# Mixer of a Macaron block: five elementwise products move from GpSimd to VectorE, and the two halves of h are handled apart

## The chip, the cores and the metric

One core of a Trainium2 chip runs the whole program. The time is device microseconds from start to end of the program, as the median of several runs. The profile is of one execution.

## The reference, cut to what matters

The input x has 8 rows of 1024 tokens with 128 features. Three blocks follow each other: half a routed FFN (8 experts, each takes its best 1024 of the 8192 tokens), the mixer block, and half a routed FFN again. The change is in the mixer block:

```python
def _mixer(x, ...):
    z, xBC, dt_raw = split(x @ in_proj_w.T)
    u, Bm, Cm = split(silu(conv_b + sum(xBC_shifted[k] * conv_w[:, k] for k in range(4))))
    Bm, Cm = Bm / (norm(Bm) + EPS), Cm / (norm(Cm) + EPS)
    dt, A = softplus(dt_raw + dt_bias), exp(A_log)
    # scan over tokens, 4 heads x 64 x 16 states
    S = 1.0 / (1.0 + dt_t ** 2 * A)
    w = S * (w - dt_t * A * ys + dt_t * Bu)
    ys = ys + dt_t * w
    o = einsum('bhdn,bn->bhd', ys, C_t)
    return ((o + D * u) * silu(z)) @ out_proj_w.T

x = x + _layernorm_mixer_block(x)          # the block, on a = layernorm(x):
h = a + _mixer(rmsnorm(a) * norm1_w, ...)
hn = rmsnorm(h) * norm2_w
block = h + (silu(hn @ gate_w.T) * (hn @ up_w.T)) @ down_w.T
```

The scan is a rotation with damping per state, so the kernel writes it as products with an amplitude (the decay) and sines and cosines of a summed phase: X waves stand for what the output reads, Y waves for what the input writes.

## The kernel before, in words

The mixer works on one row (1024 tokens) at a time; every large tile is 128 partitions by 1024 values in float32 (`P` = 128, `SEQ` = 1024, `ST` = 8 tiles of 128 tokens). All engines have their order written out by hand and wait for each other on counting semaphores (`on(engine, name, count)`).

After a fill (`dve_fill`, `act_fill`, `pe_fill`, `pool_fill`, `sp_fill`) come eight turns. A turn finishes one row, `back` (0 to 7 in turn 0 to 7), and prepares later ones: `pre` is the row that is normalized (layernorm, `xs` its rmsnorm scaling), `conv` the row whose convolution runs. Rows are handled in pairs for the waves, with both rows in one tile: an even turn (0, 2, 4) starts pair `A` (dt, phase, decay, norms of B and C), the odd turn after it (1, 3, 5) finishes it as `B` (the X and Y waves). Turns 6 and 7 have no pair, turn 7 no convolution either.

In a turn, PE transposes u and Y of the row, makes scores and chunk states, the z projections, y and the carried states (L1639), then the out projection (L1649); VectorE multiplies with silu(z) (`dve_yz`, L985), adds a to make h (`dve_h`, L992), and in halves of 512 tokens ACT squares h, VectorE sums, ACT takes the root (`act_h`, L1321), VectorE scales to `hs` (L1005). PE transposes hs (`pe_hT`, L1656) into the PSUM tile psD, ACT copies it to `hnT` with the norm weight (`act_hnT`, L1325). Then gate and up matmuls (`pe_glu`, L1669, three parts of columns in each half), silu on ACT (`act_gate`, L1333), the gate product on VectorE (`dve_gu`, L1013), the down projection (L1676), and the sum with x + h (`dve_out`, L1019). Between the gate products VectorE's list has the three taps of the convolution's second half (`dve_tap`, L940); ACT makes the first tap (`act_tap`, L1273) ahead of the first gate.

GpSimd's list in the mixer, with VectorE beside it: the square of theta in the fill, `xs` (L1796), the decay difference (L1800), the amplitude decay * dt * B (`pool_amp`, L1805), the two Y products (`pool_y`, L1811), and x + h (`pool_hx`, L1817), which waits for the gate products and for the layernorm rows of the turn before (`dve_norm_o`, L1040). ACT's function tables are loaded by hand; in a turn the one for silu is loaded ahead of both hnT copies (L1400). SP issues the copies between tiles and the loads and stores, in the order of `sp_turn`: the next Y, kmid, X, raw rows, the pair's X and Y, then stores and the next row.

Of the kernel before, what the change touches and what calls it, by code (L numbers as in the profile page):

```python
# [21 lines left out]
ALU = mybir.AluOpType  # L22
# [3 lines left out]
P = 128  # L26
# [8 lines left out]
START = 1  # L35
# [649 lines left out]
def mixer(nc, tag, x, out, normed, logits, c):  # L685
# [9 lines left out]
    with ExitStack() as ctx:  # L695
# [101 lines left out]
        def dve_rstd(dve, ch, b):  # L797
            mv, sd, rstd, ratio, shift = of(b)
            on(dve, "sd_ready", b + 1)
            if b == 2:  # L800
                on(dve, "a_ready", 4)
            elif b > 3:
                on(dve, "a_ready", 4 * b)
            if b > 2:
                on(dve, "xs_ready", b if b > 3 else 3)
            ch.link(dve, dve.reciprocal(rstd[:], sd[:]))
            dve.scalar_tensor_tensor(shift[:], mv[:, :, 0], -1.0, rstd[:, 0:ST], ALU.mult, ALU.mult).then_inc(S["rstd_ready"], 1)
            dve.tensor_tensor(ratio[:], sd[:, 0:ST], rstd[:, ST:2 * ST], ALU.mult).then_inc(S["ratio_ready"], 1)
# [21 lines left out]
            dve.tensor_copy(bc_raw[:, b * 2 * ST:(b + 1) * 2 * ST, :], psD[:, b * BANK:b * BANK + ST * HROWS].rearrange("p (g n) -> p g n", n=STATES)) \  # L830
               .then_inc(S["bc_read"], 1)

        def dve_dy(dve):
            on(dve, "kmid_ready", 1)
            dve.tensor_tensor(decay[:], cum[:], decay[:], ALU.subtract).then_inc(S["dy_ready"], 1)

        def dve_raw(dve, q, ps=psF):
# [34 lines left out]
        def dve_turns(dve, ch, q):  # L872
            on(dve, "summed", q + 1)
            tv = by_chunk(turn[:])
            ch.link(dve, dve.tensor_scalar(whole[:], tv[:, :, CH - 1], -0.5 / np.pi, None, ALU.mult))
            ch.link(dve, dve.tensor_scalar(whole_r[:], whole[:], MAGIC, None, ALU.add))
            ch.link(dve, dve.scalar_tensor_tensor(frac[:], whole_r[:], MAGIC, whole[:], ALU.subtract, ALU.subtract))
            ch.link(dve, dve.tensor_tensor_scan(base[:, 1:NCH], c["one"].to_broadcast([P, NCH - 1]),
                                                frac[:, 0:NCH - 1], 0.0, ALU.mult, ALU.add))
            dve.scalar_tensor_tensor(tv, tv, -0.5 / np.pi, bc(base[:], 2, [P, NCH, CH]), ALU.mult, ALU.subtract) \  # L880
               .then_inc(S["turn_ready"], 1)

        def dve_wave_X(dve, ch, q):

# [162 lines left out]
        def dve_fill(dve, ch):  # L1047
            dve_moments(dve, ch, 0)
            dve_moments(dve, ch, 1)
            dve_rstd(dve, ch, 0)  # L1050
            dve_xs(dve, ch, 0)
            dve_rstd(dve, ch, 1)
            dve_xs(dve, ch, 1)
            dve_moments(dve, ch, 2)
            dve_moments(dve, ch, 3)
            dve_raw(dve, 0, psC)
            dve_dt(dve, ch, 0)
            dve_under(dve, 0)
            dve_bc(dve, 0)
            dve_over(dve, 0)  # L1060
            dve_decay(dve, ch, 0)
            dve_bc(dve, 1)
            dve_dy(dve)
            dve_phase(dve, ch, 0)
            dve_norms(dve, ch, 0)
            dve_turns(dve, ch, 0)
            dve_rstd(dve, ch, 2)
            dve_bcn(dve, ch, 0)
            dve_rstd(dve, ch, 3)
            dve_wave_Y(dve, ch, 0)  # L1070
            dve_bd(dve, 0, psB)
            dve_cx(dve, 0, psD)
            dve_wave_X(dve, ch, 0)
            dve_conv(dve, 0, 0, psC)
            dve_x(dve, 0)
            dve_conv(dve, 1, 0, psF)
            dve_xs3(dve)
            dve_moments(dve, ch, 4)
# [11 lines left out]
        def dve_even(dve, ch, pre, conv, A, back):  # L1090
# [14 lines left out]
            if A is not None:  # L1105
                dve_over(dve, A)
                dve_decay(dve, ch, A)
            dve_back_norm(dve, ch, back)
            if pre is not None:
                dve_rstd(dve, ch, pre)  # L1110
# [28 lines left out]
        def dve_odd(dve, ch, pre, conv, B, back):  # L1139
            dve_utok(dve, back)  # L1140
            dve_moments_o(dve, ch, back - 1)
            if B is not None:
                dve_bd(dve, B)
            dve_mask(dve, back)
            if B is not None:
                dve_cx(dve, B)
            dve_inc(dve, back)
            dve_state(dve, back)
            if B is not None:
                dve_wave_X(dve, ch, B)  # L1150
# [24 lines left out]
            dve_out(dve, back)
            dve_logits(dve, back - 1)
# [167 lines left out]
        def act_fill(act, ch):  # L1344
# [27 lines left out]
            act.preload_act_table_set("silu_and_others")  # L1372
            act_tap(act, 1, 0)
            act_wave(act, YP, "wY_ready", "fY_ready", -1.0, 0)
            for quarter in range(2):
                act_a(act, quarter, 3)
            act_xnT(act, 2, psB)
            act_wave(act, XP, "wX_ready", "fX_ready", 1.0, 0)
            act_silu(act, 0, 0)
            for quarter in range(2, 4):  # L1380
                act_a(act, quarter, 3)
            act_silu(act, 1, 0)
            act_xnT(act, 3)
            for quarter in range(2):
# [2 lines left out]
        def act_back_norm(act, A, pre, back):  # L1387
# [9 lines left out]
            if A is not None:  # L1397
                act_bc(act, 2 * A)
            act_h(act, 1, back)
            act.preload_act_table_set("silu_and_others")  # L1400
            act_hnT(act, 0, back)
            act_hnT(act, 1, back)

        def act_even(act, ch, pre, conv, A, back):
# [309 lines left out]

        def pe_end(pe, pre, A, back):
            pe_hT(pe, 0, back)
            pe_hT(pe, 1, back)
            pe_glu(pe, 0, 0, back)
            pe_glu(pe, 0, 1, back)
            pe_glu(pe, 0, 2, back)  # L1720
            pe_glu(pe, 1, 0, back)
# [73 lines left out]
            on(pool, "bcT_done", b - b % 2)  # L1795
            pool.tensor_tensor(xs[:], a[b % A_RING][:], bc(ratio[:], 2, [P, ST, P]), ALU.mult).then_inc(S["xs_ready"], 1)  # L1796

        def pool_decay(pool, q):
            on(pool, "kmid_ready", q + 1)
            pool.tensor_tensor(decay[:], cum[:], decay[:], ALU.subtract).then_inc(S["dy_ready"], 1)  # L1800

        def pool_amp(pool, q):
            on(pool, "bd_ready", q + 1)
            on(pool, "decay_ready", q + 1)
            pool.tensor_tensor(decay[:], decay[:], dt[:], ALU.mult).then_inc(S["amp_ready"], 1)  # L1805

        def pool_y(pool, q):
            on(pool, "wY_ready", q + 1)
            on(pool, "amp_ready", q + 1)
            for part in range(2):  # L1810
                pool.tensor_tensor(YP[part][:], YP[part][:], decay[:], ALU.mult).then_inc(S["YP_ready"], 1)  # L1811

        def pool_hx(pool, b):
            pool.wait_ge(x_loaded[b % 2], START + (b // 2) * 16 + 16)
            on(pool, "gu_ready", 6 * b + 6)
            on(pool, "on_ready", b)
            pool.tensor_tensor(xin[b % 2][:], xin[b % 2][:], h[:], ALU.add).then_inc(S["hx_ready"], 1)  # L1817

        def pool_fill(pool):
            pool_square(pool)  # L1820
            pool_xs(pool, 2)
            pool_amp(pool, 0)
            pool_y(pool, 0)

        def pool_even(pool, pre, A, back):
            if A is not None:
                pool_decay(pool, A)
            if pre is not None:
                pool_xs(pool, pre)
            pool_hx(pool, back)  # L1830

        def pool_odd(pool, pre, B, back):
            if B is not None:
                pool_amp(pool, B)
                pool_y(pool, B)
            if pre is not None:
                pool_xs(pool, pre)
            pool_hx(pool, back)

# [80 lines left out]
        with nc.Block() as block:  # L1922
# [55 lines left out]
            @block.gpsimd  # L1978
            def _(pool):
                pool.memset(X4[:].rearrange("p t h s -> p (t h s)"), 0.0).then_inc(S["zeroed"], 1)  # L1980
                pool_fill(pool)
                turns(lambda pre, conv, A, back: pool_even(pool, pre, A, back), lambda pre, conv, B, back: pool_odd(pool, pre, B, back))

# [138 lines left out]
```

## Time and profile before

| | |
|---|---|
| median of 3 runs | 1300.84 us (1299.84 to 1301.78) |
| the profiled execution | 1297.05 us, its span 1294.9 us |
| granted clock of TensorE, mean | 0.871 |
| busy: PE, DVE, ACT, POOL | 938.2, 705.1, 511.9, 427.5 us |
| the mixer's stretch of the span | about 376 to 990 us |

The names of engines are those of the profile: PE is TensorE, PEld its weight loads, DVE VectorE, ACT ScalarE, POOL GpSimd, SP SyncE. Busy time is over the whole span; POOL's is mostly the indirect transfers of the two FFNs.

### The profile page before, as it was taken

What the parts mean: (1) busy time and instruction counts of PE and PEld (TensorE: products, weight loads), DVE (VectorE), ACT (ScalarE), POOL (GpSimd) and SP (SyncE); (2) the same over time, 40 slices, a digit from 0 to 9 for tenths busy, and PEclk for the clock granted to TensorE, in tenths of its full rate; (3) what the DMA queues carried; (4) which work ended last, traced back from release to release, by engine and by line L of the source; (5) the groups of instructions that cost most, each with busy time, mean ns of one, the idle gap of its engine ahead of it and who ended that gap; (6) DMA issues with size and microseconds to landing.
All of it is one profiled execution on the core that took longest, in us unless ns stands there. A gap on an engine that the chain in (4) does not pass through costs nothing. (4 is left out here: it accounts for less than half of the span.)

```text
span 1294.9 us, 24781 instructions
## 1 busy us (share of the span) xinstructions
PE 938.2 (72%) x10256; PEld 704.4 (54%) x10256; DVE 705.1 (54%) x1555; ACT 511.9 (40%) x741; POOL 427.5 (33%) x295
## 2 busy tenths in 40 slices
PE   4833797778705289788988998888783439797864
PEld 3833565555503266666675757565653436575643
DVE  6466623331147877967896779655344673432210
ACT  1232132222228486657665756443422412222221
POOL 0000578888721201020102010200000006788885
PEclk9999998889857599999998899989885557988987
DMA  7360233333350111040212111212002012433342
GB/s 202 104 138 1 63 57 65 71 57 63 36 122 1 33 30 29 13 98 19 49 37 66 35 36 35 66 35 50 19 12 47 1 37 41 74 59 63 56 63 26
DMA packets 106445, 68.21 MB, mean 53 GB/s; under 512 B 26145, under 2 KB 101025, under 8 KB 106273
## 3 DMA queue, kind: packets, MB, share of 16 engines
q1 hardware_dynamic: 59072, 44.63, 13.1%
q0 software_dynamic: 22528, 17.32, 10.5%
q10 hardware_dynamic: 24736, 4.72, 2.0%
q8 instruction: 80, 1.31, 0.4%
q14 instruction: 29, 0.23, 0.1%
HBM read 36.62 MB, written 25.69 MB: 48 GB/s over the span
## 5 line engine op out<-in xcount | busy, mean ns | idle before, releaser
L544 POOL DMA_INDIRECT f_e_rows<-normed,f_e_idx x128 | 142.9, 1116 | 183.4 <-DVE f_e_idx L508 145.0
L586 ACT ACTIVATE f_e_hid<-f_e_psH,f_e_we 128x512 f32<-128x512 f32 x128 | 88.0, 687 | 226.9 <-PE f_e_psH L618 224.6
L516 DVE TENSOR_TENSOR f_e_res<-f_e_psO,f_e_we 128x512 f32<-128x512 f32 x32 | 22.1, 692 | 262.4 <-PE f_e_psO L628 262.4
L628 PE MATMUL f_e_psO<-f_e_we,f_e_hid 128*128 128x128 f32 x1024 | 137.8, 300 | 5.4 <-ACT f_e_hid L586 5.3
L618 PE MATMUL f_e_psH<-f_e_rowsT,f_e_we 128*128 128x512 f32 x256 | 138.9, 676 | 1.4 <-ACT f_e_rowsT L579 1.3
L628 PEld LDWEIGHTS f_e_psO<-f_e_we,f_e_hid 128*128 128x128 f32 x1024 | 134.4, 215 | 9.9 <-ACT f_e_hid L586 9.9
L557 POOL DMA_INDIRECT out<-f_e_res,f_e_idx x64 | 104.7, 1635 | 27.8 <-issue 19.0
L557 POOL DMA_INDIRECT x<-f_e_res,f_e_idx x64 | 103.9, 1623 | 27.4 <-issue 18.3
L618 PEld LDWEIGHTS f_e_psH<-f_e_rowsT,f_e_we 128*128 128x128 f32 x256 | 49.2, 212 | 67.9 <-ACT f_e_hid L586 42.5
L597 PE MATMUL f_e_psL<-f_e_ids,f_e_hot 128*128 128x16 bf16 x1024 | 66.7, 207 | 20.2 <-DVE f_e_hot L501 20.2
L1817 POOL TENSOR_TENSOR m_xin<-m_xin,m_h 128x1024 f32<-128x1024 f32 x8 | 19.4, 2425 | 181.5 <-DVE m_inc L1040 181.5
L597 PEld LDWEIGHTS f_e_psL<-f_e_ids,f_e_hot 128*128 128x128 bf16 x1024 | 66.1, 166 | 21.6 <-issue 21.1
L607 PE MATMUL f_e_psT<-c_ident,f_e_rows 128*128 128x128 f32 x128 | 24.4, 322 | 68.5 <-DMA f_e_rows<-normed,f_e_idx 68.4
L501 DVE TENSOR_TENSOR f_e_hot<-f_iota_wide,f_slot_row 128x2048 bf16<-128x2048 bf16 x64 | 73.9, 1216 | 0.0
L607 PEld LDWEIGHTS f_e_psT<-c_ident,f_e_rows 128*128 128x128 f32 x128 | 16.9, 161 | 90.2 <-DMA f_e_rows<-normed,f_e_idx 84.4
L1639 PE MATMUL m_ps<-m_X,m_shared 128*64 128x64 f32 x992 | 64.2, 293 | 2.0 <-DVE m_shared L967 1.4
L1639 PEld LDWEIGHTS m_ps<-m_X,m_shared 128*64 128x64 f32 x992 | 62.8, 222 | 2.8 <-DVE m_shared L967 1.7
L940 DVE SCALAR_TENSOR_TENSOR m_u<-m_psF,c_vec,m_u 128x1023 f32<-128x1023 f32 (+2 forms) x45 | 57.4, 1275 | 4.3 <-ACT m_u L1273 2.6
L579 ACT COPY f_e_rowsT<-f_e_psT 128x512 f32<-128x512 f32 x32 | 18.7, 583 | 101.2 <-PE f_e_psT L607 101.2
L420 PE MATMUL f_t_tot<-f_t_cnt_v,c_same_expert 128*128 128x3 f32 x60 | 17.6, 364 | 47.0 <-DVE f_t_reach L335 47.0
L1676 PEld LDWEIGHTS m_psB<-c_w_down,m_shared 128*128 128x128 f32 (+1 forms) x384 | 43.5, 191 | 9.1 <-DVE m_shared L1013 9.1
L1676 PE MATMUL m_psB<-c_w_down,m_shared 128*128 128x128 f32 (+1 forms) x384 | 45.0, 276 | 4.5 <-DVE m_shared L1013 4.2
(316 smaller groups left out, 1908.8 us busy)
## 6 DMA issues: line engine op xcount, KB each, us to landing
f_e_we<-in_expert_w SPq DMA_DIRECT2D x16, 578.0 KB, 3.9
f_r_xs<-in_x SPq DMA_DIRECT2D x8, 512.0 KB, 6.3
normed<-f_r_xn ACTq DMA_DIRECT2D x8, 512.0 KB, 4.4
m_a<-x SPq DMA_DIRECT2D x8, 512.0 KB, 4.8
m_xin<-x SPq DMA_DIRECT2D x8, 512.0 KB, 5.2
m_Y<-m_YP SPq DMA_DIRECT2D x16, 256.0 KB, 3.7
m_X<-m_XP SPq DMA_DIRECT2D x64, 64.0 KB, 2.5
out<-m_xin SPq DMA_DIRECT2D x8, 512.0 KB, 3.2
```

The source lines that it names most:

```text
L501: dve.tensor_tensor(hot[:, n], iota_wide[:], bc(at_e[:, n * HOT_T:(n + 1) * HOT_T], 1, T4), ALU.is_equal) \
L516: dve.tensor_tensor(res[k][:], psO[u % 2][:].rearrange("p (c d) -> p c d", d=P), bc(we[e % 2][:, B2_AT:EXPERT_ROW], 1, [P, UCOLS, P]), ALU ...
L544: pool.indirect_dma_start(rows[k][:, n, :], None, normed[:, :], bass.IndirectOffsetOnAxis(idx[:, e, at:at + 1], 0)).then_inc(gathered[k], 16)
L557: pool.indirect_dma_start(out[:, :], bass.IndirectOffsetOnAxis(idx[:, e, at:at + 1], 0), res[k][:, n, :], None, compute_op=ALU.add).then_i ...
L586: act.activation(hid[k][:, f, :], psH[f % 2][:], ACT.Gelu_apprx_tanh, bias=we[e % 2][:, B1_AT + f:B1_AT + f + 1]).then_inc(hid_ready, 1)
L597: last = pe.matmul(psL_bank[:, 0:2 * COLS], hot[:, n, :, q], ids[e % 2][:, t].rearrange("p a c -> p (a c)"), start=(t == 0), stop=(t == TI ...
L607: last = pe.transpose(psT[u % 2][:, n * P:(n + 1) * P], rows[k][:, n, 0:P], c["ident"])
L618: pe.matmul(psH[f % 2][:], we[e % 2][:, f * P:(f + 1) * P], rowsT[u % 2][:], start=True, stop=True) \
L628: last = pe.matmul(psO[u % 2][:, n * P:(n + 1) * P], hid[u % 2][:, f, n * P:(n + 1) * P], we[e % 2][:, W2_AT + f * P:W2_AT + (f + 1) * P], ...
L940: dve.scalar_tensor_tensor(o[:, tap:], ps[:, 0:SEQ - tap], col(w), o[:, tap:], ALU.mult, ALU.add).then_inc(S["step_ready"], 1)
L1639: last = pe.matmul(scn[r][q:q + DHEAD, t * PAIRS * CH:(t + 1) * PAIRS * CH], carried[:, :, chunk], X4[:, t, head:HEADS:2, CH * r:CH * (r + ...
L1676: last = pe.matmul(psB[:, tile(t)], gu[0:size, f * SEQ + t * P:f * SEQ + (t + 1) * P], c["w_down"][0:size, tile(f)], start=(f == 0), stop= ...
```

## The change

Four kinds of product leave GpSimd's turns for VectorE: the decay difference (in even turns behind the decay scan), xs (behind the last gate product), the amplitude (behind the X products) and the two Y products (behind the first gate product), and x + h (behind the last gate product); counted by line they are five. In the fill, amplitude and Y go ahead of the X products and both convolutions, and VectorE's rstd of row 3 no longer waits for xs of row 2. GpSimd keeps the square and xs of row 2. In every turn PE takes the first gate and up matmuls between the transposes of the two halves of h, and ACT copies hnT of half 0 ahead of the table load. In the fill ACT takes the copy of row 2, one quarter of row 3 and the X wave earlier.

```diff
         def dve_rstd(dve, ch, b):
...
-            if b > 2:
-                on(dve, "xs_ready", b if b > 3 else 3)
+            if b == 2:
+                on(dve, "xs_ready", 1)
+            elif b > 3:
+                on(dve, "xs_ready", b)
...
+        def dve_xs_usual(dve, b):
+            on(dve, "a_ready", 4 * b + 4)
+            on(dve, "ratio_ready", b + 1)
+            on(dve, "xT_done", b)
+            on(dve, "bcT_done", b - b % 2)
+            dve.tensor_tensor(xs[:], a[b % A_RING][:], bc(of(b)[3], 2, [P, ST, P]), ALU.mult).then_inc(S["xs_ready"], 1)
+
+        def dve_hx(dve, b):
+            dve.wait_ge(x_loaded[b % 2], START + (b // 2) * 16 + 16)
+            on(dve, "h_ready", 2 * b + 2)
+            dve.tensor_tensor(xin[b % 2][:], xin[b % 2][:], h[:], ALU.add).then_inc(S["hx_ready"], 1)
+
+        def dve_dy(dve, q):
+            on(dve, "kmid_ready", q + 1)
             dve.tensor_tensor(decay[:], cum[:], decay[:], ALU.subtract).then_inc(S["dy_ready"], 1)
...
+        def dve_amp(dve, ch, q):
+            on(dve, "bd_ready", q + 1)
+            on(dve, "decay_ready", q + 1)
+            dve.tensor_tensor(decay[:], decay[:], dt[:], ALU.mult).then_inc(S["amp_ready"], 1)
+
+        def dve_y(dve, q):
+            on(dve, "wY_ready", q + 1)
+            on(dve, "amp_ready", q + 1)
+            for part in range(2):
+                dve.tensor_tensor(YP[part][:], YP[part][:], decay[:], ALU.mult).then_inc(S["YP_ready"], 1)
...
             dve_wave_X(dve, ch, 0)
+            dve_amp(dve, ch, 0)
+            dve_y(dve, 0)
+            dve_x(dve, 0)
             dve_conv(dve, 0, 0, psC)
-            dve_x(dve, 0)
             dve_conv(dve, 1, 0, psF)
... (dve_even)
                 dve_decay(dve, ch, A)
+                dve_dy(dve, A)
             dve_back_norm(dve, ch, back)
...
             dve_gu(dve, 1, 2, back)
+            dve_hx(dve, back)
             if back:
                 dve_norm_o(dve, ch, back - 1)
+            if pre is not None:
+                dve_xs_usual(dve, pre)
... (dve_odd)
                 dve_x(dve, B)
+                dve_amp(dve, ch, B)
             dve_gu(dve, 0, 0, back)
+            if B is not None:
+                dve_y(dve, B)
             if conv is not None:
                 dve_tap(dve, 1, 1, conv)
...
             dve_gu(dve, 1, 2, back)
+            dve_hx(dve, back)
+            if pre is not None:
+                dve_xs_usual(dve, pre)
             dve_norm_o(dve, ch, back - 1)
... (act_fill)
             act_wave(act, YP, "wY_ready", "fY_ready", -1.0, 0)
-            for quarter in range(2):
+            act_xnT(act, 2, psB)
+            act_a(act, 0, 3)
+            act_wave(act, XP, "wX_ready", "fX_ready", 1.0, 0)
+            for quarter in range(1, 4):
                 act_a(act, quarter, 3)
-            act_xnT(act, 2, psB)
-            act_wave(act, XP, "wX_ready", "fX_ready", 1.0, 0)
             act_silu(act, 0, 0)
-            for quarter in range(2, 4):
-                act_a(act, quarter, 3)
             act_silu(act, 1, 0)
... (act_back_norm)
             act_h(act, 1, back)
+            act_hnT(act, 0, back)
             act.preload_act_table_set("silu_and_others")
-            act_hnT(act, 0, back)
             act_hnT(act, 1, back)
... (pe_end)
             pe_hT(pe, 0, back)
+            pe_glu(pe, 0, 0, back)
             pe_hT(pe, 1, back)
-            pe_glu(pe, 0, 0, back)
             pe_glu(pe, 0, 1, back)
...
-        def pool_decay(pool, q):
-        def pool_amp(pool, q):
-        def pool_y(pool, q):
-        def pool_hx(pool, b):
...
         def pool_fill(pool):
             pool_square(pool)
             pool_xs(pool, 2)
-            pool_amp(pool, 0)
-            pool_y(pool, 0)
-        def pool_even(pool, pre, A, back):
-        def pool_odd(pool, pre, B, back):
...
                 pool_fill(pool)
-                turns(lambda pre, conv, A, back: pool_even(pool, pre, A, back), lambda pre, conv, B, back: pool_odd(pool, pre, B, back))
```

## Rows read from the trace of the kernel before

**Rows 1.** Stretches of the span: us, then PE, PEld, DVE, ACT, POOL busy, PEclk, DMA.

```profile
376.00:990.00 614.00, 490.22 (x7424) 355.21 (x7424) 433.12 (x824) 344.44 (x423) 67.92 (x30) 0.89 0.18 42
683.00:689.00 6.00, 6.00 (x33) 5.76 (x33) 2.30 (x4) 3.14 (x7) 4.68 (x2) 0.64 0.01 3
```

**Rows 2.** POOL's groups of instructions: busy us, mean ns, idle before.

```profile
L1817 POOL TENSOR_TENSOR m_xin<-m_xin,m_h 128x1024 f32<-128x1024 f32 x8 | 19.4, 2425 | 181.5 <-DVE m_inc L1040 181.5
```

**Rows 3.** Timeline of DVE in the fill: start, duration, instruction, [idle before].

```profile
421.89 0.25 DVE L806 RECIPROCAL c_iota<-c_iota 128x16 f32<-128x16 f32 x1 [3.38 <-POOL m_xs L1796]
...
422.34 1.22 DVE L896 SCALAR_TENSOR_TENSOR m_phase<-m_phase,m_theta 128x1024 f32<-128x1024 f32 x1
...
428.98 1.94 DVE L887 TENSOR_SCALAR m_XP<-m_theta 128x1024 f32<-128x1024 f32 x1
430.96 3.25 DVE L888 SCALAR_TENSOR_TENSOR m_XP<-m_XP,m_theta 128x1024 f32<-128x1024 f32 x1
...
447.61 1.21 DVE L826 TENSOR_TENSOR m_xs<-m_a,c_iota 128x1024 f32<-128x1024 f32 x1
```

**Rows 4.** Timeline of POOL in the fill.

```profile
419.89 1.90 POOL L1796 TENSOR_TENSOR m_xs<-m_a,m_moments 128x1024 f32<-128x1024 f32 x1 [18.95 <-ACT m_a L1195]
```

**Rows 5.** Timeline of DVE in turn 3.

```profile
658.77 3.17 DVE L977 TENSOR_TENSOR m_shared<-m_shared,m_skip 128x1024 f32<-128x1024 f32 x1
...
662.99 2.04 DVE L959 COPY m_inc<-m_ps 128x512 f32<-128x512 f32 x2
...
692.67 2.35 DVE L932 TENSOR_TENSOR m_XP<-m_XP,m_cum 128x1024 f32<-128x1024 f32 x2
695.38 0.69 DVE L1013 TENSOR_TENSOR m_shared<-m_sg,m_ps 128x512 f32<-128x512 f32 x1 [0.36 <-ACT m_sg L1333]
...
697.18 0.68 DVE L1013 TENSOR_TENSOR m_shared<-m_sg,m_ps 128x512 f32<-128x512 f32 x1
```

**Rows 6.** Timeline of ACT in turn 3.

```profile
662.12 2.01 ACT L1311 COPY m_inc<-m_ps 128x512 f32<-128x512 f32 x2 [2.03 <-PE m_ps L1601]
...
691.21 1.28 ACT L1400 ACT_TABLE_LOAD   x1
692.50 1.27 ACT L1325 ACTIVATE m_hnT<-m_ps,c_vec 128x512 f32<-128x512 f32 x2
...
694.75 0.60 ACT L1333 ACTIVATE m_sg<-m_ps 128x512 f32<-128x512 f32 x1
```

**Rows 7.** Timeline of PE in turn 3.

```profile
682.37 6.18 PE L1649 MATMUL m_psB<-c_w_out,m_inc 128*128 128x128 f32 x32 [3.31 <-DVE m_inc L985]
...
692.37 0.66 PE L1656 MATMUL m_ps<-c_ident,m_hs 128*128 128x128 f32 x4 [1.39 <-DVE m_hs L1005]
693.24 1.12 PE L1669 MATMUL m_ps<-m_hnT,c_w_gate 128*128 128x512 f32 x2 [0.22 <-ACT m_hnT L1325]
694.21 1.02 PE L1669 MATMUL m_ps<-m_hnT,c_w_up 128*128 128x512 f32 x2
```

**Rows 8.** Timelines of PE, ACT and DVE in turn 0.

```profile
482.94 2.48 DVE L985 TENSOR_TENSOR m_inc<-m_zs,m_ps 128x512 f32<-128x512 f32 x4 [1.45 <-ACT m_zs L1287]
...
492.17 1.04 PE L1656 MATMUL m_ps<-c_ident,m_hs 128*128 128x128 f32 x8
492.81 1.27 ACT L1325 ACTIVATE m_hnT<-m_ps,c_vec 128x512 f32<-128x512 f32 x2 [0.55 <-PE m_ps L1656]
495.96 1.26 DVE L940 SCALAR_TENSOR_TENSOR m_u<-m_psF,c_vec,m_u 128x1023 f32<-128x1023 f32 x1
508.80 5.62 PE L1676 MATMUL m_psB<-c_w_down,m_shared 128*128 128x128 f32 x48
514.94 1.22 DVE L1019 TENSOR_TENSOR m_xin<-m_xin,m_psB 128x1024 f32<-128x1024 f32 x1 [3.70 <-POOL m_xin L1817]
```

**Rows 9.** Timeline of DVE in turns 1 and 3, two waits for PE.

```profile
561.67 0.69 DVE L1013 TENSOR_TENSOR m_shared<-m_sg,m_ps 128x512 f32<-128x512 f32 x1 [1.68 <-PE m_ps L1669]
...
710.39 1.22 DVE L1019 TENSOR_TENSOR m_xin<-m_xin,m_psB 128x1024 f32<-128x1024 f32 x1 [3.49 <-PE m_psB L1676]
```

More of the change, by code:

```diff
@@ L831, in dve_bc @@
                .then_inc(S["bc_read"], 1)
-        def dve_dy(dve):
-            on(dve, "kmid_ready", 1)
+        def dve_xs_usual(dve, b):
[10 more added lines that the diff above has]
+            on(dve, "kmid_ready", q + 1)
             dve.tensor_tensor(decay[:], cum[:], decay[:], ALU.subtract).then_inc(S["dy_ready"], 1)
@@ L1062, in dve_fill @@
             dve_bc(dve, 1)
-            dve_dy(dve)
+            dve_dy(dve, 0)
             dve_phase(dve, ch, 0)
@@ L1796, in pool_xs @@
             pool.tensor_tensor(xs[:], a[b % A_RING][:], bc(ratio[:], 2, [P, ST, P]), ALU.mult).then_inc(S["xs_ready"], 1)
-        def pool_decay(pool, q):
-            on(pool, "kmid_ready", q + 1)
-            pool.tensor_tensor(decay[:], cum[:], decay[:], ALU.subtract).then_inc(S["dy_ready"], 1)
-        def pool_amp(pool, q):
-            on(pool, "bd_ready", q + 1)
-            on(pool, "decay_ready", q + 1)
-            pool.tensor_tensor(decay[:], decay[:], dt[:], ALU.mult).then_inc(S["amp_ready"], 1)
-        def pool_y(pool, q):
[L1808 to L1811, printed above, removed]
-        def pool_hx(pool, b):
[L1814 to L1817, printed above, removed]
         def pool_fill(pool):
@@ L1821, in pool_fill @@
             pool_xs(pool, 2)
-            pool_amp(pool, 0)
-            pool_y(pool, 0)
-        def pool_even(pool, pre, A, back):
[L1826 to L1830, printed above, removed]
-        def pool_odd(pool, pre, B, back):
[L1833 to L1838, printed above, removed]
         rows_of = lambda dram, b: dram[:, b:b + 1, :, :].rearrange("p o t d -> p (o t) d")
```

## Prediction

> **What bounds the kernel now.** I call the eight turns of the mixer turn 0 to turn 7, by the batch row that finishes in them; turns 0, 2, 4 also start a pair of rows (dt, phase, norms), turns 1, 3, 5 finish one (X and Y waves). The first view is the table of stretches: the mixer takes 614 of the 1294.9 us, and in it PE is busy 490, VectorE 433, ScalarE 344 and GpSimd 68 us [rows 1]. No engine is full, so the order within a turn decides; the profile's chain of waits covers only the last FFN, and I followed each turn through the timelines of DVE, ACT and PE. A turn alternates between two limits: VectorE, where its queue shows no idle time (waves, the stretch from the second half of hs to the gate products), and PE, where VectorE waits (carried states, down projection, transposes of the next row). VectorE waits for GpSimd at three places only: once in the fill, and at the row's sum in turns 0 and 2.
>
> The second view is GpSimd's groups: a sum h + x takes 2.4 us there [rows 2], and VectorE does a like one in 1.21, or 2.35 for two in a row [rows 5]. So 27 moved instructions (3 decay differences, 4 amplitudes, 8 Y products, 4 xs, 8 sums h + x) bring some 27 x 1.17 = 32 us to VectorE. Where each lands decides its price.
>
> The third view is DVE's timeline next to GpSimd's. While GpSimd multiplies, a VectorE instruction with two SBUF inputs stretches: 3.25 us twice in the fill, against 1.22 for a like one [rows 3]; and L977 of turn 3 takes 3.17 [rows 5], as if held for 1.95. The Trainium skill, SBUF — State Buffer, section "SBUF: two separate sides", calls this an exclusive lock on a shared port pair, held for a whole instruction, the other side blocking fully; the trace agrees (3.25 - 1.22 = 2.03, most of one GpSimd product). By that rule alone the change is a gain, since every stall goes; that is the first rival below.
>
> **The change, part by part.**
>
> *Fill.* rstd of row 3 now doesn't wait for GpSimd's xs of row 2: it stood idle 3.38 us [rows 3]. But the Y wave that then starts at some 419.0 meets that xs, from 419.89 for 1.90 us [rows 4], so I count 1.5 of the 3.4 (bounds: 0.75 if VectorE waits out the product and what follows it, 3.4 if it isn't held at all). From the Y wave's first instruction to L887 stand 6.64 us without idle [rows 3], kept. L887, L888 and L889 lose their stalls: 1.94 + 3.25 + 3.25 become about 0.7 + 1.2 + 1.2, a gain of 5.3. Amplitude and two Y products come in: 3 x 1.13 = 3.4 lost. X products wait for the sine of X on ACT, but amplitude and Y cover that, as the first convolution did before. xs of row 3, before at 447.61 [rows 3], comes 1.5 + 5.3 - 3.4 = 3.4 earlier. PE's transposes of row 3 and all of turn 0 follow it. I take -3.4, bounds -2.7 and -5.3.
>
> *Turns 1, 3, 5: amplitude and Y.* Turn 3 before: X products end at 692.67 + 2.35 = 695.02, the first gate product starts at 695.38 after a short wait for the gate's silu, and then tap, gate product, tap, gate product follow every 1.79 us with no idle [rows 5]. Amplitude (1.13) goes in ahead of the first gate product and Y (2.27) directly behind it, in a queue that is full until the third tap; the later gate products are a ping-pong with ACT, each waiting for the one before, so nothing absorbs it. Work hidden before under PE and ACT is now on the path to the down projection, and down starts the tail that PE sets. So Y costs 2.3 in full. Amplitude alone would cost 1.13 - 0.36.
>
> *All turns: the halves of h.* PE now does the transposes of half 0, then the first gate and up matmuls, then half 1. ACT's list is: sd of half 1, hnT of half 0, table load, hnT of half 1, the tap copy, first gate silu. That silu stands behind hnT of half 1, which waits for transposes that stand behind four matmuls. In turn 3: sd has ended when the load starts at 691.21; hnT 0 now comes first, one of the two in 1.27, and ends at 691.85, the load of 1.28 at 693.15 [rows 6]; gate and up take PE from 691.9 to 693.6 (0.43 a matmul, from a gate pair of 0.97 start to start and the next pair's 0.86); then half 1, whose hs was there at 692.32, 0.66 [rows 7], is done at 694.3; hnT 1 at 694.95, tap copy at 696.05, silu at 696.6. Before, silu ended at 695.35 [rows 6]. So the first gate product starts 1.2 later, which covers amplitude. Together: +1.2 + 2.3 = 3.5 in such a turn, 3.65 in turn 5.
>
> Turn 3 gets 0.9 back: L977's stall goes, and L959 followed it at 662.99 without waiting [rows 5]; of the 1.95 only 0.9 counts, for ACT's copy of the same state, free to go as soon as PE had made it, started at 662.12 [rows 6]. In turns 1 and 5 VectorE waited for PE there anyway: nothing. Turn 1's first gate product waited 1.68 for PE [rows 9] at its gate and up matmuls; I take +2.4 (bounds 1.7, all of the wait used, and 3.5, none). Sum of the three: 2.4 + 2.6 + 3.65 = 8.6.
>
> *Turns 0, 2, 4: the halves again.* Here the two halves' transposes ran together, 8 in 1.04 us, hnT of both followed, and the table load was already over [rows 8]. Now in turn 0 hnT 0 ends 493.45, the load 494.7, PE's four matmuls 495.2, half 1 at 495.8, hnT 1 at 496.4, tap copy at 497.6: the tap that VectorE began at 495.96 [rows 8] begins at 497.6, 1.6 late, and gate products and down with it. In turn 4 VectorE has no rstd ahead, so 2.1. The tail gives part back: in turn 0 the row's sum waited 3.70 us for GpSimd and started at 514.94, though down had ended at 508.80 + 5.62 = 514.42 [rows 8]; now VectorE has h + x done before down ends. So turn 0 costs 1.2; turn 2, alike with a shorter wait, 0.8; turn 4 was waiting for PE and pays 2.1. Sum 4.1. The decay difference costs nothing: VectorE waits right behind it in all three turns, 1.45 us for silu of z in turn 0 [rows 8], much the same in the others (cover gone: 1.13 each).
>
> *h + x and xs in turns 1, 3, 5.* 2.3 us ahead of norm_o, hidden: the row's sum waits 3.49 for down in turn 3 [rows 9], as in turn 5; in turn 1, with moments behind it too, 1.1 stick out, ahead of a longer wait for PE's logits. SP's stores and loads behind norm_o start 2 us later, with a turn to spare; its copies of Y stand behind eight copies of X and are read in the next turn, so Y from VectorE comes in time. Turns 6 and 7: h + x is hidden likewise; the halves cost 1.3 and 0.8 by the same steps.
>
> Sum: -3.4 + 8.6 + 4.1 + 1.3 + 0.8 = +11.4 us. The profiled execution took 1297.05 (span 1294.9 and 2.15 around it), so 1308.4; the median of the runs is 1300.84, 3.8 above it, so I forecast **1312**. 2.6 us (0.2%) is about what can be told from no change.
>
> **The rivals.**
>
> *The stalls win (faster).* One mechanism: VectorE's stalls under GpSimd's products go (fill, up to 5.3 net; L977 in turns 1, 3, 5, 1.1 to 2.0 each, 5 us), and the added products fall into waits of VectorE. 1300.84 - 10.3 = 1290.5. It needs 2.3 us of idle VectorE between first and fourth gate product of turns 1, 3, 5; the rows show none [rows 5]. Chance 0.13.
>
> *Nothing to be seen.* PE's stretches hide the shifts: the tail from down on is PE's, so only what delays down counts; if the half order were neutral (hnT 1 not late), the turns would cost 3 x (0.8 + 2.3) - 0.9 - 1.3 = 7 and the fill return 5.3: 1302.5. Chance 0.09.
>
> *PE's clock falls more often.* After waits the granted clock falls: in 683 to 689 us it was 0.64 in the mean, so partly at 1.2 GHz instead of 2.4 [rows 1], and the out projection took 6.18 there, after PE had waited 3.31 [rows 7]; 6 x (1 - 0.64) is 2.2 us lost. The new order adds idle PE of 1.6 us in each even turn; a fall like that in four turns more adds 8 to 9: over 1320. If turn 3's earlier start keeps it warm, 2.3 less. Chance of over 1320: 0.06.
>
> **How the numbers follow.** Forecast 0.72, with its own range of 1304 to 1320 (fill 0.7 up and 1.9 down, turn 1 0.7 to 1.1, clock 5 to 8). The range must take in the nothing case: 1300 to 1320 leaves out most of the first rival and the clock's tail. Faster 0.13, same 0.09, slower 0.78.
>
> **What the profile after would show.** VectorE's xs of row 3 some 3.4 us earlier, no 3.25 in the fill; in turn 3, first gate product about 1.2 later after the X products than amplitude needs, two Y products of 1.21 behind it and no idle; hnT of half 1 behind the gate matmuls in every turn; down in turn 5 3.6 us later after its hs; no wait for GpSimd at the row's sum. I am wrong if the silu of the first gate isn't late, if the taps behind Y start without delay, or if clock drops differ by more than a few us.

## The result and the profile after

The changed kernel takes 1306.43 us (median of 12 runs, 1301.74 to 1312.13); the kernel before, on the same chip, 1299.97 (12 runs, 1297.76 to 1301.78). The ratio is 1.0052, with an interval of 1.0036 to 1.0067: slower by 6.5 us, 4.7 to 8.7. The forecast had +11.4. The profiled execution took 1307.61 us (span 1305.4), 10.6 above that of before.

First, where the work went: PE's, VectorE's, ScalarE's and GpSimd's totals on the page of the kernel after, then the stretch of [rows 1] (us, PE, PEld, DVE, ACT, POOL, PEclk, DMA).

```profile
PE 940.6 (72%) x10256; PEld 704.8 (54%) x10256; DVE 725.8 (56%) x1582; ACT 511.8 (39%) x741; POOL 365.2 (28%) x268
```

```profile
376.00:990.00 614.00, 484.30 (x7400) 347.96 (x7400) 452.80 (x845) 344.09 (x426) 5.20 (x3) 0.91 0.18 42
```

27 instructions went from GpSimd to VectorE, which is busy 20 us longer in the mixer: the forecast's 32 us of products, less some 11 us of stalls beside GpSimd that are gone. PE is busy 6 us less in the same window (for 24 fewer matmuls in it) and its mean granted clock stands at 0.91 against 0.89. The forecast's sum had no term for that last pair; it comes back below.

The fill on DVE, kernel after (start, duration, instruction, [idle before]):

```profile
420.58 1.22 DVE L921 SCALAR_TENSOR_TENSOR m_phase<-m_phase,m_theta 128x1024 f32<-128x1024 f32 x1
421.83 2.27 DVE L922 TENSOR_SCALAR m_YP<-m_phase 128x1024 f32<-128x1024 f32 x1
...
428.80 0.68 DVE L912 TENSOR_SCALAR m_XP<-m_theta 128x1024 f32<-128x1024 f32 x1
429.52 1.23 DVE L913 SCALAR_TENSOR_TENSOR m_XP<-m_XP,m_theta 128x1024 f32<-128x1024 f32 x1
430.78 1.23 DVE L914 SCALAR_TENSOR_TENSOR m_XP<-m_XP 128x1024 f32<-128x1024 f32 x1
431.92 1.22 DVE L900 TENSOR_TENSOR m_decay<-m_decay,m_dt 128x1024 f32<-128x1024 f32 x1
433.24 2.36 DVE L906 TENSOR_TENSOR m_YP<-m_YP,m_decay 128x1024 f32<-128x1024 f32 x2
...
445.92 1.22 DVE L828 TENSOR_TENSOR m_xs<-m_a,c_iota 128x1024 f32<-128x1024 f32 x1
```

And GpSimd's one product there:

```profile
421.60 1.95 POOL L1832 TENSOR_TENSOR m_xs<-m_a,m_moments 128x1024 f32<-128x1024 f32 x1 [18.95 <-ACT m_a L1232]
```

The wait of 3.38 and the stalls of 1.94, 3.25 and 3.25 of [rows 3] are gone, the amplitude (L900) and Y (L906) stand in their place, and L922 is held: 2.27, where L912, a like one, takes 0.68 a little later. The Trainium skill, SBUF — State Buffer, section "SBUF: two separate sides", says the loser of the shared port pair blocks fully. The trace agrees: GpSimd's product ends at 423.55, and 0.55 later L922 is done.

Turn 3 on DVE, ACT and PE, kernel after, to be read against [rows 5], [rows 6], [rows 7] and [rows 9]:

```profile
659.59 1.22 DVE L1002 TENSOR_TENSOR m_shared<-m_shared,m_skip 128x1024 f32<-128x1024 f32 x1
...
664.23 1.08 DVE L984 COPY m_inc<-m_ps 128x512 f32<-128x512 f32 x1 [1.67 <-PE m_ps L1637]
...
693.17 2.35 DVE L957 TENSOR_TENSOR m_XP<-m_XP,m_cum 128x1024 f32<-128x1024 f32 x2
695.44 1.22 DVE L900 TENSOR_TENSOR m_decay<-m_decay,m_dt 128x1024 f32<-128x1024 f32 x1
697.08 0.69 DVE L1038 TENSOR_TENSOR m_shared<-m_sg,m_ps 128x512 f32<-128x512 f32 x1 [0.42 <-ACT m_sg L1370]
697.69 2.35 DVE L906 TENSOR_TENSOR m_YP<-m_YP,m_decay 128x1024 f32<-128x1024 f32 x2
699.96 1.28 DVE L965 SCALAR_TENSOR_TENSOR m_u<-m_psF,c_vec,m_u 128x1023 f32<-128x1023 f32 x1
701.15 0.68 DVE L1038 TENSOR_TENSOR m_shared<-m_sg,m_ps 128x512 f32<-128x512 f32 x1
...
714.02 1.22 DVE L1044 TENSOR_TENSOR m_xin<-m_xin,m_psB 128x1024 f32<-128x1024 f32 x1 [1.23 <-PE m_psB L1712]
```

```profile
691.60 0.67 ACT L1362 ACTIVATE m_hnT<-m_ps,c_vec 128x512 f32<-128x512 f32 x1
692.28 1.28 ACT L1437 ACT_TABLE_LOAD   x1
694.78 0.69 ACT L1362 ACTIVATE m_hnT<-m_ps,c_vec 128x512 f32<-128x512 f32 x1 [1.21 <-PE m_ps L1692]
695.36 1.20 ACT L1310 ACTIVATE m_u<-m_psF,c_vec 128x1024 f32<-128x1024 f32 x1
696.45 0.59 ACT L1370 ACTIVATE m_sg<-m_ps 128x512 f32<-128x512 f32 x1
```

```profile
692.32 1.12 PE L1705 MATMUL m_ps<-m_hnT,c_w_gate 128*128 128x512 f32 x2 [0.84 <-ACT m_hnT L1362]
693.28 1.02 PE L1705 MATMUL m_ps<-m_hnT,c_w_up 128*128 128x512 f32 x2
694.14 0.60 PE L1692 MATMUL m_ps<-c_ident,m_hs 128*128 128x128 f32 x4
694.58 1.02 PE L1705 MATMUL m_psB<-m_hnT,c_w_gate 128*128 128x512 f32 x2
697.10 1.12 PE L1705 MATMUL m_ps<-m_hnT,c_w_up 128*128 128x512 f32 x2 [1.50 <-ACT m_sg L1370]
```

PE does half 0's gate and up before half 1's transposes; ACT therefore waits 1.21 with hnT of half 1 (L1362) at the head of its queue, and the silu of the first gate stands behind that. VectorE makes the amplitude in the meantime and still waits 0.42. From the end of the X products to the first gate product it is 697.08 - (693.17 + 2.35) = 1.56 us, where [rows 5] give 0.36: 1.2 later, the figure of the forecast. Y follows, 2.27 from start to start, and nothing in front of the tap or the next gate product absorbs it. h + x and xs lie under PE's down projection: the row's sum (L1044) still waits 1.23 for PE, where [rows 9] had 3.49.

Turn 0 on DVE, kernel after:

```profile
496.68 1.28 DVE L965 SCALAR_TENSOR_TENSOR m_u<-m_psF,c_vec,m_u 128x1023 f32<-128x1023 f32 x1 [1.79 <-ACT m_u L1310]
...
515.29 1.22 DVE L1044 TENSOR_TENSOR m_xin<-m_xin,m_psB 128x1024 f32<-128x1024 f32 x1 [1.39 <-PE m_psB L1712]
```

The first tap waits 1.79 for ACT; in [rows 8] it had no wait. The sum, which waited 3.70 for GpSimd there, now waits for PE.

### The profile page after: what moved, and what is told of

Read it like the earlier page. It is cut to its first block and busy times, and to the rows that moved or that the text cites. A ratio compares the mean times of both kernels' runs of the same rounds, so it can differ in the third digit from the quotient of the medians.

```text
span 1305.4 us, 24780 instructions
## 1 busy us (share of the span) xinstructions
PE 940.6 (72%) x10256; PEld 704.8 (54%) x10256; DVE 725.8 (56%) x1582; ACT 511.8 (39%) x741; POOL 365.2 (28%) x268
## 3 DMA queue, kind: packets, MB, share of 16 engines
q10 hardware_dynamic: 24736, 4.72, 2.0%
## 5 line engine op out<-in xcount | busy, mean ns | idle before, releaser
L392 POOL COPY f_iota_wide<-c_iota_bf 128x2048 bf16<-128x2048 bf16 x2 | 3.8, 1891 | 615.1 <-SPq L307 577.3
L557 POOL DMA_INDIRECT out<-f_e_res,f_e_idx x64 | 104.6, 1634 | 27.9 <-issue 21.6
L965 DVE SCALAR_TENSOR_TENSOR m_u<-m_psF,c_vec,m_u 128x1023 f32<-128x1023 f32 (+2 forms) x45 | 57.5, 1277 | 11.4 <-ACT m_u L1310 9.6
```

Of the source, the lines that this page charges most:

```text
L557: pool.indirect_dma_start(out[:, :], bass.IndirectOffsetOnAxis(idx[:, e, at:at + 1], 0), res[k][:, n, :], None, compute_op=ALU.add).then_i ...
L965: dve.scalar_tensor_tensor(o[:, tap:], ps[:, 0:SEQ - tap], col(w), o[:, tap:], ALU.mult, ALU.add).then_inc(S["step_ready"], 1)
```

## The experiments

For all of them I cut each of the eight turns into five stretches and added up each stretch over the turns (DVE's timeline): *front* (from the copy of u, L949 before, to the product with silu(z)), *out* (from there to the end of hs), *gap* (end of hs to the first gate product), *gates* (start of the first to start of the sixth gate product), *tail* (from there to the next turn's copy of u). VectorE and ACT mostly set gap and gates, PE most of the rest. PE sets a gap too where its gate matmuls run at the low clock: turn 1's took 4.39 us in the first execution of before (granted clock 0.61) and 3.07 in the second (1.00). Before: front 236.3, out 79.0, gap 33.6, gates 75.0, tail 99.3. After: 234.3, 77.4, 44.2, 80.3, 97.7.

**The change with the halves as they were.** All moved products stay on VectorE; PE and ACT get their old order back.

```
 def pe_end:          hT(0); hT(1); glu(0,0); ...
 def act_back_norm:   table load; hnT(0); hnT(1)
```

> The changed kernel with the order of before at the halves of h, on PE and on ACT; all moved products stay on VectorE. Theory (the first gate silu stands behind hnT of half 1, which stands behind four matmuls): the 1.2 to 2.3 us that each turn lost ahead of the first gate product come back, some 9 us in all (amplitude keeps 0.7 of it in turns 1, 3, 5), so about 1297 us, ratio to before 0.996 to 0.999. Rival (the moved products carry the loss, the order of the halves is neutral): within 2 us of the changed kernel, ratio 1.004 to 1.007.

Measured 1299.80 us (12 runs) against 1298.56 (33 runs), ratio 1.0007, 0.9983 to 1.0030, where 0.996 to 0.999 was expected. In its profile the gap is back at 33.9. Turn 3's silu ends before the amplitude does, so the gate product no longer waits for it:

```profile
695.50 0.60 ACT L1370 ACTIVATE m_sg<-m_ps 128x512 f32<-128x512 f32 x1
```

```profile
696.83 0.68 DVE L1038 TENSOR_TENSOR m_shared<-m_sg,m_ps 128x512 f32<-128x512 f32 x1
...
708.85 0.68 DVE L1038 TENSOR_TENSOR m_shared<-m_sg,m_psB 96x512 f32<-96x512 f32 x1 [2.30 <-PE m_psB L1705]
```

So the order of the halves carries most of the loss; the moved products, with the fill's gain, come out at nothing that can be told from zero, not at the gain that I expected. The last row shows why a single profile misleads: in turns 3 and 5 of this execution PE's gate matmuls ran at a low granted clock (0.54 in turn 3, 2.02 us for a pair instead of 1.02), and gates stands at 83.9 for it.

**The halves alone**, on the kernel before:

```
 def pe_end:          hT(0); glu(0,0); hT(1); ...
 def act_back_norm:   hnT(0); table load; hnT(1)
```

> The kernel before with only the new order at the halves of h, on PE and on ACT. Theory: 1.9 us more in turns 0, 2, 2.3 in turn 4, 1.2 in the others, some 10 to 11 us, ratio 1.007 to 1.009. Rival (neutral order): ratio 0.999 to 1.001. Second rival (the earlier first gate matmuls help): under 0.998.

Measured 1306.52 us (10 runs) against 1298.56, ratio 1.0062, 1.0035 to 1.0089: slower as expected, but by 8.0 us instead of 10 to 11 (which the interval still holds), with the gap at 41.8 (+8.2) and gates unchanged at 75.2. In turn 3 ACT shows the order that does it, hnT behind a wait for PE and the silu behind hnT:

```profile
698.63 0.69 ACT L1325 ACTIVATE m_hnT<-m_ps,c_vec 128x512 f32<-128x512 f32 x1 [1.21 <-PE m_ps L1656]
699.21 1.20 ACT L1273 ACTIVATE m_u<-m_psF,c_vec 128x1024 f32<-128x1024 f32 x1
700.30 0.59 ACT L1333 ACTIVATE m_sg<-m_ps 128x512 f32<-128x512 f32 x1
```

**PE's new order, but the silu first.** The changed kernel, with hnT of half 1 moved behind the first gate's silu on ACT.

```
 def act_back_norm:   hnT(0); table load
 def act_even, act_odd: ... gate silu(0,0); hnT(1); ...
```

> The changed kernel, but ACT takes hnT of half 1 behind the first gate silu; PE as in the changed kernel. Theory: the tap copy and the silu no longer wait for the transposes of half 1, 1.8 us earlier in turns 0, 2, 4, 6, 7, 0.4 in turns 1, 3, 5 (VectorE's amplitude is then the later one), 10 us in all, so about 1296 us, ratio to before 0.995 to 0.998. Rival (what is lost is PE's time between the halves, not ACT's order): as the changed kernel, 1.004 to 1.007.

Measured 1298.04 us (12 runs) against 1298.56, ratio 0.9999, 0.9978 to 1.0021. The gap falls to 31.4, below that of before, so it is ACT's list, not PE's order, that makes the silu late. In turn 3 nothing waits any more:

```profile
689.44 1.21 ACT L1310 ACTIVATE m_u<-m_psF,c_vec 128x1024 f32<-128x1024 f32 x1
690.55 0.59 ACT L1370 ACTIVATE m_sg<-m_ps 128x512 f32<-128x512 f32 x1
691.02 0.69 ACT L1362 ACTIVATE m_hnT<-m_ps,c_vec 128x512 f32<-128x512 f32 x1
```

The gap is 12.9 us shorter than in the changed kernel, but the ratio only 0.53% lower, some 6.9 us. The gain that I expected (0.995 to 0.998) was not there in full: half of what the gap gave was lost elsewhere.

**Y of turns 1, 3, 5 back on GpSimd**, the rest of the change kept.

```
 def dve_odd:   - dve_y(dve, B)
 GpSimd, odd turns: + wait wY_ready, amp_ready; Y products
```

> The changed kernel, but the two Y products of turns 1, 3, 5 are GpSimd's again. Theory (Y lies whole on the path between first and fourth gate product, and GpSimd's Y meets only VectorE instructions that read PSUM): 1.9 us less in each of three turns, 5.7 in all, 1300 to 1301 us, ratio to before 0.999 to 1.002. Rival (VectorE is held up by GpSimd's Y by as much as it saves): as the changed kernel, 1.004 to 1.007.

Measured 1297.15 us (12 runs) against 1298.56, ratio 0.9992, 0.9964 to 1.0020; 0.60% under the changed kernel's ratio, some 7.8 us where 5.7 was expected. In turns 1, 3 and 5 the stretch of the gates takes 8.2 against 10.47: 2.27 each, the price that the forecast put on Y. While GpSimd makes Y in turn 3,

```profile
695.23 4.69 POOL L1836 TENSOR_TENSOR m_YP<-m_YP,m_decay 128x1024 f32<-128x1024 f32 x2 [131.40 <-DVE m_decay L900]
```

VectorE's taps and gate products, each with an input in PSUM, are not stretched:

```profile
695.51 0.69 DVE L1038 TENSOR_TENSOR m_shared<-m_sg,m_ps 128x512 f32<-128x512 f32 x1 [0.42 <-ACT m_sg L1368]
696.11 1.28 DVE L965 SCALAR_TENSOR_TENSOR m_u<-m_psF,c_vec,m_u 128x1023 f32<-128x1023 f32 x1
697.30 0.68 DVE L1038 TENSOR_TENSOR m_shared<-m_sg,m_ps 128x512 f32<-128x512 f32 x1
```

**A late silu alone.** By now lateness made more in the profiles than in the times. The kernel before got nothing but extra table loads on ACT ahead of the tap copy, two in turns 0, 2 and 4, one in the others.

```
 act_back_norm(...)
+act.preload_act_table_set("silu_and_others")   (twice in turns 0, 2, 4)
```

> The kernel before, all orders as they were, with table loads of ScalarE (1.28 us each, of the same table again) ahead of the first tap copy and silu: two in turns 0, 2, 4, one in the others. That makes the first gate product about 1.8 us later in turns 0, 2, 4 and 1.3 in 3, 5, 6, 7, 0.5 in turn 1: 11 us, nearly what the new order of the halves does, without a change on PE. Theory A (any such lateness is given back in part by PE, which after more rest is granted a higher clock): 5 to 9 us more than before and a higher mean granted clock, ratio 1.004 to 1.007. Rival B (what was given back comes from PE's first gate matmuls running earlier): the whole 10 to 11 us, ratio 1.0075 to 1.009, clock as before.

Measured 1302.61 us (12 runs) against 1299.83 (34 runs), ratio 1.0021, 0.9999 to 1.0044. The gap is 7.6 longer, less than intended: turns 0 and 2 gave only 0.7 each, turn 7 nothing. Turn 3's gate product:

```profile
695.34 0.69 DVE L1013 TENSOR_TENSOR m_shared<-m_sg,m_ps 128x512 f32<-128x512 f32 x1 [2.22 <-ACT m_sg L1333]
```

7.6 us later in the gaps, 2.8 in the time (interval -0.1 to 5.7). That is far from rival B's 10 to 11 and below theory A's 5 to 9, whose low end the interval reaches. Theory A's other sign is missing: the mean granted clock of the profiled execution is 0.866, where the three of the kernel before (below) have 0.871, 0.865 and 0.865. Nor does that execution give anything back: its eight turns take 530.5 us, 8.1 more than the mean of those three (522.4). So what is given back shows in the times alone here, and its cause isn't shown. No product was moved, so it needs neither GpSimd nor VectorE's load.

**The fill alone**, on the kernel before: rstd without its wait, amplitude and Y in VectorE's and ACT's new places.

```
 dve_fill:  wave X; + amp(0); + Y(0); x(0); conv(0) ...
 pool_fill: xs(2)          (amp and Y taken out)
```

> The kernel before with the changes of the fill alone (amplitude and Y of the first pair on VectorE, rstd of row 3 without the wait, ACT's order of the fill). Theory: 3.4 us earlier xs of row 3 and no other change, ratio 0.9965 to 0.9985. Rival (hidden behind the first turn's waits): 0.999 to 1.001.

Measured 1295.30 us (12 runs) against 1299.83, ratio 0.9954, 0.9929 to 0.9980: -4.5 between the medians, -6.0 by the ratio, somewhat more than the -3.4 of the forecast, which lies inside the interval.

**All moves but Y, halves as before:**

```
 after, with the old halves order, and Y of turns 1, 3, 5 on GpSimd
```

> The changed kernel with the order of before at the halves of h and with Y of turns 1, 3, 5 on GpSimd: fill, amplitude, xs, decay difference and h + x remain moved. Theory: only amplitude costs (0.7 us in three turns), the fill and the stalls give 3.4 and 0.9, the sums no longer waited for give 0.5 to 1 in turns 0 and 2: ratio 0.995 to 0.998. Rival (the moved products cost something else that I don't see): 1.000 or more.

Measured 1293.95 us (12 runs), ratio 0.9951, 0.9926 to 0.9976. That is the fill's gain and nothing more, within 3 us: amplitude, decay differences, h + x and xs on VectorE cost and bring nothing that shows in sum.

**The version that the experiments point to:** PE's new order, the silu first (in turns 0, 2, 4 the table load ahead of hnT of half 0 too), Y on GpSimd.

```
 def act_back_norm:   turns 0, 2, 4: table load; hnT(0)   else: hnT(0); table load
 def act_even, act_odd: ... gate silu(0,0); hnT(1); ...
 def dve_odd:   - dve_y      GpSimd, odd turns: + Y products
```

> The changed kernel with both repairs: ACT takes hnT of half 1 behind the first gate silu (in turns 0, 2, 4 the table load stays ahead of hnT of half 0), and Y of turns 1, 3, 5 is GpSimd's. Theory: ahead of the first gate product 1.9 us less than the changed kernel in turns 0, 2, 4, 0.5 in 1, 3, 5, 1.8 and more in 6 and 7, 11 us; between the gate products 2.3 less in three turns, 7 us; of these 18 up to half is given back by the clock: 1289 to 1294 us, ratio 0.992 to 0.996. Rival (the repairs don't add): as the better of the two alone, 0.998 to 1.001.

Measured 1290.83 us (11 runs) against 1299.83, ratio 0.9926, 0.9902 to 0.9950: 9 us faster than before, inside the 1289 to 1294 that was expected, and faster than the changed kernel. Turn 3 on DVE has neither Y nor a wait from the X products to the fourth gate product:

```profile
688.59 2.35 DVE L957 TENSOR_TENSOR m_XP<-m_XP,m_cum 128x1024 f32<-128x1024 f32 x2
690.86 1.22 DVE L900 TENSOR_TENSOR m_decay<-m_decay,m_dt 128x1024 f32<-128x1024 f32 x1
692.00 0.68 DVE L1038 TENSOR_TENSOR m_shared<-m_sg,m_ps 128x512 f32<-128x512 f32 x1
692.59 1.27 DVE L965 SCALAR_TENSOR_TENSOR m_u<-m_psF,c_vec,m_u 128x1023 f32<-128x1023 f32 x1
```

**Two more executions of each kernel**, to see what repeats and where lateness is given back.

> The kernel before once more, for what repeats between two executions of the same program. Both theories say: in every turn the stretch from the end of hs to the first gate product (33.5 us in the sum of the eight turns) and the stretch of the gate products (75.0 us) repeat within 1 us. Theory A, the lateness is given back by TensorE's clock at places that move: the stretches in which TensorE sets the pace (out projection, carried states, down, transposes of the next row; in the sum some 236 and 99 us) differ by 2 us or more between the executions, turn by turn. Rival B, it is given back by order, at fixed places: these repeat too, within 1 us.

> The changed kernel once more. Both theories: the stretch from the end of hs to the first gate product repeats within 1 us of 44.2, the gate products within 1 us of 80.3, so 10.7 and 5.3 us above before. Theory A: the other stretches of the turns move by 2 us or more from execution to execution, and in the mean over the executions stand some 5 to 8 us below those of before. Rival B: they repeat, and what is given back stands at the same turns each time.

> A third execution of the kernel before: as for the second one.

> A third execution of the changed kernel: as for the second one.

They took 1294.84 and 1294.52 us (before), 1305.54 and 1304.82 (after), one run each on one chip. With the first profiles, three executions of each kernel:

```
             before                 after              mean
front  236.3  233.3  231.7   234.3  235.0  234.0      +0.7
out     79.0   81.1   79.4    77.4   77.7   77.4      -2.3
gap     33.6   33.7   34.7    44.2   43.7   44.0     +10.0
gates   75.0   75.0   76.2    80.3   80.3   80.3      +4.9
tail    99.3  100.5   98.4    97.7   98.2   97.8      -1.5
```

Gap and gates repeat (twice the kernel before moves by a little over 1), and hold +14.9 us of lateness. Of it 3.8 are given back in *out* and *tail*, where PE sets the pace, and 0.7 are added in *front*: 3.1 in all, where theory A had expected 5 to 8. The turns together are 11.8 longer. Single stretches of a turn move by 1.4 to 2.5 us between executions of one kernel, while others repeat to the hundredth: turn 1's *out* took 9.69, 11.64 and 10.57 before, and 9.13, 9.13 and 9.14 after. Both theories hold a part: the changed kernel mostly repeats, the kernel before moves. The out projection of turn 1 in the second execution of before and in the first of the changed kernel:

```profile
546.08 6.54 PE L1649 MATMUL m_psB<-c_w_out,m_inc 128*128 128x128 f32 x32 [1.89 <-DVE m_inc L985]
```

```profile
549.26 3.84 PE L1685 MATMUL m_psB<-c_w_out,m_inc 128*128 128x128 f32 x32 [2.23 <-DVE m_inc L1010]
```

The same 32 matmuls, 2.7 us apart, each after a wait of some 2 us; the granted clock over them is 0.56 and 1.00. Two groups of matmuls summed over the eight turns (PE from 450 to 987 us: busy us, mean ns, idle before), the second execution of before, then the first of after:

```profile
L1649 PE MATMUL m_psB<-c_w_out,m_inc 128*128 128x128 f32 x256 | 38.9, 324 | 15.3 <-DVE m_inc L985 15.3
L1576 PE MATMUL m_psB<-m_xnT,c_w_in 128*128 128x512 f32 x64 | 36.4, 697 | 0.0
```

```profile
L1612 PE MATMUL m_psB<-m_xnT,c_w_in 128*128 128x512 f32 x64 | 36.2, 694 | 0.0
L1685 PE MATMUL m_psB<-c_w_out,m_inc 128*128 128x128 f32 x256 | 35.1, 302 | 14.2 <-DVE m_inc L1010 14.2
```

Their sum is 75.6, 75.3 and 74.8 us in the three executions of before, 71.3, 71.6 and 70.9 in those of after: PE is 4 us quicker at these two. Over all 7256 matmuls of the eight turns it is 2 us quicker (busy 454.7, 453.7 and 454.6 us before, 452.6, 452.4 and 451.7 after). Over all traces the sum of the two groups goes by the gap: where the gap is 41 to 44 us (the changed kernel three times, the halves alone, Y on GpSimd, the late silu) the sum is 70.0 to 73.3; where it is 31 to 35 (before three times, moves only, silu first, fill only, the old halves with Y on GpSimd, silu first with Y on GpSimd) it is 73.5 to 77.6. PE as a whole doesn't go by the gap. With the late silu alone it is busy for 457.4 us with the same 7256 matmuls, more than before. The mean granted clock from 450 to 990 us is 0.95 in the changed kernel, with the halves alone and with Y on GpSimd, where PE's new order and the late silu come together; it is 0.93 to 0.94 in all others, with the late silu alone (0.93) and with the silu first (0.93) too.

## Why the prediction was right, and where not

**Right in direction, too high in size:** 1312 was forecast, 1306.4 measured, +11.4 against +6.5 (4.7 to 8.7).

*The fill* went as told. From the softplus product (L840 before, L854 after) to xs of row 3 it takes 53.41, 53.40 and 53.41 us before, 50.01 to 50.02 after: -3.4 in each execution. GpSimd's xs held L922 for 1.6, so that 1.9 of the wait came back where 1.5 was counted; the stalls gave 5.3 as forecast, amplitude and Y took 3.6 for 3.4. By itself the fill brought 4.5 us between the medians (6.0 by the ratio, 2.6 to 9.2).

*Late silu and amplitude.* Gap and gates together, mean over three executions, against the forecast: +1.9 for 1.6 in turns 0 and 2, +2.4 for 2.1 in turn 4, +2.7, +2.6 and +2.6 for 2.4, 3.5 and 3.65 in turns 1, 3 and 5, +0.7 for 1.3 and +0.2 for 0.8 in turns 6 and 7: 14.9 against 17. Turns 3 and 5 come out below the forecast for two reasons. A later first gate product takes up 0.3 of a wait that the gate products of before had anyway (gates of turn 3: 8.5 before, 8.2 with the halves alone and with the late silu alone). And each of the two has one execution of before in which PE's gate matmuls ran at a low granted clock (gap 4.35 at 0.67, 4.72 at 0.64, instead of 3.07 at 1.00).

*Y* cost its 2.27 a turn; in the times 7.3 us (changed kernel with old halves against the same with Y on GpSimd) and 7.8 (changed kernel against Y on GpSimd), for 6.9 forecast. The chips differ, so each of these is good to some 4 us.

*Costed at nothing, and nothing:* h + x, xs and the decay differences; even the 1.1 that was to stick out in turn 1 isn't seen (tail 12.1, before 12.8 to 13.6).

*Two steps failed.* The first is the sum over the turns: it let nearly all lateness stand, except for 0.9 in turn 3 and 1.2 in the tails of turns 0 and 2. The 0.9 didn't come: L1002 takes 1.22 instead of 3.17, but then VectorE waits 1.67 for PE at the next copy, and turn 3's front is no shorter (28.5 against 27.9). In the third execution of before the stall wasn't there either: L977 takes 1.23, and VectorE waits 1.25 for PE at L959. The tails of turns 0 and 2 came (11.0 to 10.6, 13.3 to 12.1). What the sum lacked is that *out* and *tail* get shorter, by 3.8 us, at a higher granted clock in the changed kernel; that the longer gap brings this about isn't shown, as the late silu alone did not. Turn lengths changed by +1.3, +0.5, 0, +3.1, +3.5, +3.3, 0 and +0.2, where the forecast had 1.2, 2.4, 0.8, 2.6, 2.1, 3.65, 1.3 and 0.8: 11.8 for 14.8, with the largest miss in turn 1, where *out* fell by 1.5 and the tail by 1.0. With the fill's 3.4 that makes +8.4; the mixer's end lies 10.3 later in the profiles, since the softplus product itself started 1.4 later in these executions, ahead of the change, and turn 0 0.5 later behind xs. That the profiles come within about 1 us of the forecast's +11.4 is thus in part luck: 1.9 of their 10.3 come ahead of the turns and have nothing to do with the sum.

The second is the step from the sum to the time. The forecast added 3.8 us, by which the median of before lay above its profiled execution; the median of the changed kernel lies 1.2 below its own (1306.43 against 1307.61). From profile to profile the change is +10.6 for 11.4. So of the 5.8 us by which the forecast (1312.2 before rounding) is too high, the sum has 0.8 and this term 5.0. Before's profiled execution (1297.05) lies below each of its 12 timed runs (lowest 1297.76); why, the runs don't show.

*The rivals.* "The stalls win" failed at its own condition: there is no idle VectorE between the first and fourth gate products for Y to fall into. "Nothing to be seen" failed because the order of the halves is not neutral. "PE's clock falls more often" had the sign wrong for this change: the granted clock of the changed kernel is 0.870 to 0.873 in the mean of a profiled execution, 0.865 to 0.871 before.

*What stays open:* the profiled executions differ by 10.3 us at the mixer's end in the mean, the timed runs by 6.5. Four executions of before that were taken singly took 1294.5 to 1297.1, below its median of 1300 on the first chip, but inside the 1292 to 1306 of its runs on two other chips. Why PE is granted a higher clock in the changed kernel was not settled. Over 14 traces two of PE's groups are quicker where the gap is long, but the experiment that lengthened the gap without a new order on PE had neither the higher mean clock nor less PE time. Why its time rose by only 2.8 us stays open too.

## What to carry to other kernels

When one list is reordered to feed one engine sooner, read the in-order lists of the others: what PE won by taking half 0 first, ACT lost by keeping hnT of half 1 ahead of the silu that everything waited for. A product that is slow on GpSimd may stay there if it is off the path and its neighbours on VectorE read PSUM: moving it cost its full VectorE time. On a PE-paced kernel, measure what lateness in one stretch costs before counting it in full: 7.6 us in the gap cost 2.8 with the late silu (interval -0.1 to 5.7), 8.2 cost 8.0 (4.5 to 11.6) with the halves alone. And read a single profile of PE-paced stretches as one draw.

## What the runs showed of the hardware that was not expected

PE's granted clock was not lower where the gap in front of the gate products was 7 to 11 us longer: from 450 to 990 us it was 0.95 in the mean in the changed kernel and 0.93 with the late silu alone, against 0.93 before. The out projection and in-projection took 70.0 to 73.3 us in the six traces with the longer gap, 73.5 to 77.6 in the others. The Trainium skill, TensorE: Matmul & The Clock Gate, section "HAM oscillation — how this bites in real kernels", describes idle gaps of TensorE that send its clock down. The falls themselves are in these traces, to 1.2 from 2.4 GHz: the out projection of turn 1 took 6.54 and 3.84 us for the same 32 matmuls, at a mean granted clock of 0.56 and 1.00. But where they land is not told by the pause ahead of them, which was 1.89 us for the slow one and 2.23 for the quick one; a pause of 1.96 stood ahead of a slow one (5.47, third execution of before) and of a quick one (3.84, third of the changed kernel).

Where GpSimd's products held VectorE up in these traces, VectorE worked from SBUF alone: a scalar_tensor_tensor took 3.25 us instead of 1.22, a tensor_scalar 2.27 instead of 0.68. Taps and gate products, with one input in PSUM, kept their 1.28 and 0.68 beside GpSimd's Y.
